# Gated graph network on one core: nodes in runs of 128, adjacency and first x loaded in parts

## What was changed

Node n of an entry now lies on partition n mod 128, in run n div 128 (before, partition n div 4, place n mod 4). The adjacency comes in four loads of 128 rows, each with a semaphore of its own, and each is turned into one bank as soon as it is there; its copy goes to a quarter of the columns of all four parts of the turned adjacency. The first x entry is loaded in two halves, and VectorE's statistics begin with the first half. The number of warming transposes goes from 23 to 16. The aggregation of the first slot waits for all four high parts before its first pass, and its passes are in another order.

```diff
-        x_v = x.rearrange("(g s) (p m) d -> g s p m d", s=SETS, m=M)
-        out_v = out.rearrange("(g s) (p m) d -> g s p m d", s=SETS, m=M)
+        x_v = x.rearrange("(g s) (m p) d -> g s p m d", s=SETS, m=M)
+        out_v = out.rearrange("(g s) (m p) d -> g s p m d", s=SETS, m=M)
...
-        WARMING = 23
+        WARMING = 16
...
         def prep_parts(i):
-            name, m = PREP[i]
+            name, k = PREP[i]
             if name == "adj":
-                return adjT_hi[:, m, :], adjT_lo[:, m, :]
+                rows = slice(k * P, (k + 1) * P)
+                return adjT_hi[:, :, rows], adjT_lo[:, :, rows]
...
+        def prep_bank(i):
+            ps = bank[PREP_BANK[i]][:, :]
+            return ps.rearrange("p (m n) -> p m n", m=M) if PREP[i][0] == "adj" else ps
...  SyncE
-            load_x(0, 0)
-            sp.dma_start(adj_rows[:, :, :], adj.rearrange("(q k) n -> q k n", k=M)).then_inc(adj_loaded, 16)
+            halves = [parts_of_bank(t) for t in range(2)]
+            sp.dma_start(x_in[0][:, halves[0], :], x_v[0, 0][:, halves[0], :]).then_inc(half_loaded, 16)
+            sp.dma_start(x_in[0][:, halves[1], :], x_v[0, 0][:, halves[1], :]).then_inc(x_loaded[0], 16)
+            adj_by_rows = adj.rearrange("(k q) n -> k q n", k=M)
+            for k in range(M):
+                sp.dma_start(adj_rows[:, k, :], adj_by_rows[k]).then_inc(adj_loaded[k], 16)
...  TensorE, prepare
-                    if m == 0:
-                        pe.wait_ge(adj_loaded, 16)
-                    cols = adj_rows[:, :, :].rearrange("q k (p m) -> q k m p", m=M)
-                    for k in range(M):
-                        last = pe.transpose(dst[:, k * P:(k + 1) * P], cols[:, k, m, :], ident[:, :])
+                    pe.wait_ge(adj_loaded[k], 16)
+                    for m in range(M):
+                        cols = slice(m * P, (m + 1) * P)
+                        last = pe.transpose(dst[:, cols], adj_rows[:, k, cols], ident[:, :])
...  TensorE, aggregate_first
+                pe.wait_ge(prep_hi, M)
                 for t in range(2):
                     pe.wait_ge(first_hi, t + 1)
-                    pe.wait_ge(prep_hi, 2 * t + 2)
                     one_pass(t, hn_hi, adjT_hi)
+                for t in range(2):
                     pe.wait_ge(first_lo, t + 1)
                     one_pass(t, hn_lo, adjT_hi)
-                    pe.wait_ge(prep_lo, 2 * t + 2)
+                prepare(M)
+                pe.wait_ge(prep_lo, M)
+                for t in range(2):
                     one_pass(t, hn_hi, adjT_lo)
-                    if t == 0:
-                        prepare(4)
...  TensorE, opening
-            prepare(0)
-            prepare(1)
-            turn_first(0)
-            prepare(2)
-            turn_first(1)
-            prepare(3)
+            for k in range(M):
+                prepare(k)
+            for t in range(2):
+                turn_first(t)
...  ScalarE, opening
-            split_half(0, 0, 0)
             prepare(0)
             prepare(1)
-            split_half(0, 0, 1)
+            split_half(0, 0, 0)
             prepare(2)
             prepare(3)
+            split_half(0, 0, 1)
...  VectorE, statistics_by_halves
-                dve.wait_ge(x_loaded[0], 16)
+                dve.wait_ge(half_loaded, 16)
                 dve.bn_stats(stats[:, 0, :], x_in[0][:, 0, :])
...
+                dve.wait_ge(x_loaded[0], 16)
                 dve.bn_stats(stats[:, 2, :], x_in[0][:, 2, :])
```

More of the change, by code:

```diff
@@ L111, in gated_graph_network @@
         pool_passed, dve_passed, sp_passed = sem("pool_passed"), sem("dve_passed"), sem("sp_passed")
-        adj_loaded = sem("adj_loaded")
+        adj_loaded = [sem(f"adj{k}_loaded") for k in range(M)]
+        half_loaded = sem("half_loaded")
         w_loaded = {n: sem(f"{n}_loaded") for n in w_rows}
@@ L118, in gated_graph_network @@
         out_stored = [sem(f"out_stored{s}") for s in range(SETS)]
-        x_v = x.rearrange("(g s) (p m) d -> g s p m d", s=SETS, m=M)
-        out_v = out.rearrange("(g s) (p m) d -> g s p m d", s=SETS, m=M)
-        PREP = [("adj", m) for m in range(M)] + [(n, 0) for n in ("u3", "w4", "w3", "w5", "u5")]
+        x_v = x.rearrange("(g s) (m p) d -> g s p m d", s=SETS, m=M)
+        out_v = out.rearrange("(g s) (m p) d -> g s p m d", s=SETS, m=M)
+        PREP = [("adj", k) for k in range(M)] + [(n, 0) for n in ("u3", "w4", "w3", "w5", "u5")]
         PREP_BANK = [4, 5, 6, 7, 4, 6, 7, 6, 7]
         BANK_FREE = {M: 1, M + 1: 3, M + 2: 4, M + 3: M + 2, M + 4: M + 3}
-        WARMING = 23
+        WARMING = 16
         SUMMED = ["w4", "w3", "w5"]
@@ L298, in _ @@
                              allow_slow_non_contiguous=True).then_inc(bias_loaded, 16)
+            sp.wait_ge(half_loaded, 16)
             for s in range(SETS):
@@ L557, in prepare @@
                 act.wait_ge(prep_turned, i + 1)
-                copy(prep_parts(i)[0], bank[PREP_BANK[i]][:, :]).then_inc(prep_hi, 1)
+                copy(prep_parts(i)[0], prep_bank(i)).then_inc(prep_hi, 1)
             def slot(p, j, opening, last):
@@ L732, in prepare @@
                 hi, lo = prep_parts(i)
-                low(lo, bank[PREP_BANK[i]][:, :], hi).then_inc(prep_lo, 1)
+                low(lo, prep_bank(i), hi).then_inc(prep_lo, 1)
             def take_hidden(p, j):
```

## The program it belongs to

```python
# x (16, 512, 256), adj (512, 512), f32; D = 256, T = 3
h = relu(layernorm(x))
for _ in range(3):
    a  = einsum('nm,bmd->bnd', adj, h)          # adj is in_mat and out_mat
    av = concatenate([a, a], axis=-1)
    z  = sigmoid(av @ w3.T + w3_b + h @ u3.T + u3_b)
    r  = sigmoid(av @ w4.T + w4_b + h @ u3.T + u3_b)
    hv = tanh(av @ w5.T + w5_b + (r * h) @ u5.T + u5_b)
    h  = (1 - z) * h + z * hv
return x + h
```

## The kernel as it stood

| | |
|---|---|
| median of three runs | 934.31 us |
| profiled execution: its own time | 934.48 us |
| profiled execution: span | 932.6 us |
| TensorE matmul busy | 926.1 us (99%) |
| VectorE busy | 705.3 us (76%) |
| ScalarE busy | 492.5 us (53%) |
| share of the chain that ended last: TensorE | 98% |
| share of the same chain: load of the adjacency | 1% |
| first x entry landed | 4.24 us |
| adjacency landed | 6.77 us |

### Its profile

One profiled execution on the slowest core, in us unless ns is written; L12 is line 12 of the kernel. 1 busy time (PEld: TensorE's weight loads), 2 busy tenths in 40 slices (PEclk: granted clock), 3 DMA queues, 4 the chain that ended last, 5 costly groups with the idle time before them and its releaser, 6 DMA issues.

```text
span 932.6 us, 11954 instructions
## 1 busy us (share of the span) xinstructions
PE 926.1 (99%) x4107; PEld 767.3 (82%) x4107; DVE 705.3 (76%) x1244; ACT 492.5 (53%) x812; POOL 23.8 (3%) x27
## 2 busy tenths in 40 slices
PE   9999999999999999999999999999999999999997
PEld 8888888888888888888888888888888888888886
DVE  6878877678777787778877688766887579866765
ACT  5555455555654455555654555545555555555543
POOL 3000000000000000000000000000000000000000
PEclk9999999999999999999999999999999999999999
DMA  6221332213322233232232322313233222331112
GB/s 226 91 91 50 124 143 91 90 67 134 113 90 102 77 113 112 90 113 89 90 135 87 116 76 104 135 71 109 90 112 135 70 87 90 135 121 60 46 46 91
DMA packets 55503, 93.55 MB, mean 100 GB/s; under 512 B 7232, under 2 KB 40512, under 8 KB 55360
## 3 DMA queue, kind: packets, MB, share of 16 engines
q1 hardware_dynamic: 55488, 93.35, 27.9%
HBM read 44.05 MB, written 40.89 MB: 91 GB/s over the span
## 4 chain that ended last, share of the span: by engine, by line
PE 98%; DMA 1%; DVE 0%; ACT 0%; issue 0%; SPq 0%; DVEq 0%
PE bank L353 97%; DMA adj_rows<-in_adj 1%; PE bank L415 1%; PE bank L388 0%; PE bank L399 0%; DVE h_last L756 0%; DVE cand L754 0%; DVE x_out L762 0%; PE bank L366 0%; ACT cand L634 0%; PE bank L375 0%; SPq L219 0%; DVEq L753 0%
## 5 line engine op out<-in xcount | busy, mean ns | idle before, releaser
L827 DVE TENSOR_TENSOR rh<-r_buf,hf 128x512 f32<-128x512 f32 x96 | 65.7, 691 | 131.7 <-ACT r_buf L591 131.7
L353 PE MATMUL bank<-adjT_hi,hn_hi 128*128 128x512 f32 x376 | 146.3, 389 | 0.0
L353 PE MATMUL bank<-adjT_lo,hn_hi 128*128 128x512 f32 x376 | 146.3, 389 | 0.0
L353 PE MATMUL bank<-adjT_hi,hn_lo 128*128 128x512 f32 x376 | 146.3, 389 | 0.0
L615 ACT ACTIVATE cand<-bank,gate_bias 128x512 f32<-128x512 f32 x94 | 64.9, 690 | 98.0 <-PE bank L353 97.9
L514 ACT ACTIVATE a_hi<-bank 128x512 fp32r<-128x512 f32 x96 | 56.7, 592 | 109.8 <-PE bank L353 108.9
L591 ACT ACTIVATE r_buf<-bank,gate_bias 128x512 f32<-128x512 f32 x96 | 66.2, 690 | 68.7 <-PE bank L353 68.7
L645 DVE TENSOR_TENSOR a_lo<-bank,a_hi 128x512 fp32r<-128x512 f32 x96 | 65.5, 683 | 43.1 <-ACT a_hi L514 43.1
L514 ACT ACTIVATE u_kept<-bank 128x512 f32<-128x512 f32 x96 | 57.5, 599 | 72.9 <-PE bank L353 72.9
L769 DVE TENSOR_TENSOR cand<-z_buf,cand 128x512 f32<-128x512 f32 x94 | 63.0, 670 | 26.7 <-ACT cand L615 26.6
L353 PEld LDWEIGHTS bank<-adjT_lo,hn_hi 128*128 128x128 f32 x376 | 70.6, 188 | 14.7
(11 more groups left out here) (106 smaller groups left out, 1861.9 us busy)
## 6 DMA issues: line engine op xcount, KB each, us to landing
h_bounce<-h_blocks SPq DMA_DIRECT2D x47, 512.0 KB, 2.6
h_nodes<-h_bounce SPq DMA_DIRECT2D x188, 128.0 KB, 2.8
x_in<-in_x SPq DMA_DIRECT2D x16, 512.0 KB, 4.3
x_out<-x_in SPq DMA_DIRECT2D x16, 512.0 KB, 2.8
f_bounce<-f_blocks SPq DMA_DIRECT2D x15, 512.0 KB, 2.6
f_feats<-f_bounce SPq DMA_DIRECT2D x60, 128.0 KB, 2.8
out<-x_out SPq DMA_DIRECT2D x14, 512.0 KB, 2.7
w_rows<-in_L_gnn_w_w SPq DMA_DIRECT2D x3, 512.0 KB, 8.3
```

The source lines that it names most:

```text
L353: last = pe.matmul(dst[:, :], w, m, start=start and i == 0, stop=stop and i == len(passes) - 1, skip_group_check=onto)
L827: dve.tensor_tensor(rh[:, c, :], r_buf[:, c, :], hf[s][:, c, :], ALU.mult).then_inc(rh_ready, 1)
```

## Expected

TensorE was taken to bound the body, and the adjacency's load until 6.77 us, then TensorE, the opening. A gain of 0.6 us there less 0.1 for VectorE's later splits took 934.3 to 933.8 us, range 932.8 to 935.2 us.

## On the chip

The kernel needs nearly the same time, 0.14% more.

| | before | after |
|---|---|---|
| median | 934.43 us (20 runs) | 935.93 us (20 runs) |
| lowest to highest | 934.10 to 935.01 | 934.36 to 937.06 |
| profiled execution, its own time / span | 934.48 / 932.6 us | 935.70 / 933.9 us |
| half of x / all of x landed | – / 4.24 us | 3.52 / by 4.47 us |
| adjacency landed | 6.77 us, all of it | its quarters at 6.39, 7.3, 7.9 and 8.5 us |

The ratio after to before is 1.0014, 95% interval 1.0008 to 1.0021: slower by about 1.5 us, or 0.16% of the medians. The single times also scatter over 2.7 us where those of before scattered over 0.9 us.

A forecast was written before the change was run, and what follows sets the result against it.

The forecast's parts named there:

- the sign: Whole kernel: faster, from 934.3 to 933.8 us; chance of faster by over 0.2% 0.06, of within 0.2% 0.87.
- Landing times: Opening: the adjacency's quarters land at about 5.2, 5.9, 6.5 and 7.1 us, the first just as 16 warmings end.
- The step to the fast pace: Opening: TensorE changes to full rate near 7.1 us; if that stays, seven warmings turned into real turns save 0.77 us.
- ScalarE's copies as the new bound: Opening: four copies of 0.53 us behind the second quarter; TensorE starts near 9.3 instead of 9.88 us, gain 0.6 us.
- Nothing in the body: Body: 1 KB pieces in x's loads and stores meet a TensorE that never waits for them, so zero.
- The way to the other side: Opening: late quarters, TensorE waiting, full rate some 4 us later, net about 2 us: 936.3 us; over 0.2% slower 0.07.

## Review

### Why the prediction was wrong

The prediction was 933.8 us with a range up to 935.2; the measured median is 935.93 us. That the change would lie within 0.2% was right (0.16%), and the sign was wrong.

The main cause of the slower time is the splitting of the first x load in two. It pushes the adjacency from second to third place in the queue, the transfers all but pause from 3.7 to 4.8 us, and the adjacency's first quarter lands at 6.39 us, 1.2 us after the 16 warming transposes have ended. With x put back into one load, and all else of the change kept, the kernel took 933.85 us, 2.1 us less. With x split alone, in the old kernel, it took 938.74 us, 4.3 us more than before; there TensorE stood still long enough for its clock to fall.

- **Landing times: the step that failed.** The prediction placed the adjacency's quarters at 5.2, 5.9, 6.5 and 7.1 us from the old landings (x at 4.24, all of the adjacency at 6.77 us), as if the stream kept its rate whatever the number of loads. They came at 6.39, 7.3, 7.9 and 8.5 us, 1.2 to 1.4 us later. With x in one load they came at 5.17, 6.0, 7.0 and 7.6 us, and TensorE went from its last warming at 5.21 us straight into the first: the estimate was good for the queue of the old kernel. There the first quarter was 0.05 us ahead of the end of the warmings, which is luck as much as reckoning.
- **The step to the fast pace.** Near the start a transpose takes about 0.21 us, later about 0.11. The prediction read the step between the two at 7.1 us and let it stay there "if that moment stays". In the kernel before it came at 6.72 us, by the trace's first record of the granted clock; in the changed kernel at 10.42 us, and all sixteen turns of the adjacency went at the slow pace. It is not a fixed moment: with 23 warmings in the changed kernel it came at 4.36 us, with x in one load at 6.75 us. As long as TensorE's filler lasts until the real operands land, a step within it costs nothing; with less filler a late step falls on real work. In the old kernel with only the warmings cut to 16, four of eleven runs took 1.5 us more and seven took nothing more, which fits this. It would also explain the changed kernel's scatter of 2.7 us, but only one of its executions was profiled, so that isn't shown.
- **The division of the 1.5 us.** With 23 warmings the changed kernel took 935.07 us. That suggests some 0.8 us for the pace and 0.7 us for quarters that are late even then, since ScalarE's four copies behind the second quarter ended at 10.17 us. The intervals of the two kernels overlap, so the division is not certain.
- **ScalarE's copies as the new bound, first pass near 9.3 us, gain 0.6 us.** Right as a mechanism, where the load is on time: with x in one load the first pass started at 9.21 us behind those copies. The time was then 933.85 us, 0.5 us below the kernel before, with an interval (0.9988 to 1.0007) that doesn't rule out no gain. In the changed kernel itself TensorE, at the slow pace, was later than the copies.
- **Nothing in the body, whatever the 1 KB pieces do.** Right: 922.7 us from the first pass to the end of the span, before and after.
- **Statistics with the first half.** They began 0.7 us earlier (3.52 for 4.24 us), and nothing came of it: the normalised x waits for ScalarE behind the first adjacency copies.
- **The way to the other side.** The prediction named it: late quarters, TensorE standing still, a step some 4 us later, 936.3 us. It is what happened, with the step 3.7 us later and a median of 935.93 us; its chance of 0.07 for over 0.2% was for that size, but the range stopped at 935.2 us and so left the milder form out.

### What to carry to other kernels

Splitting a load to begin work on its first part changes the place of every load behind it; in this opening the adjacency's place counted for more than its bytes, so the load that ends the longest wait belongs among the first two, and what is gained by the split (0.7 us of statistics here) must lie on the chain. Filler work that keeps TensorE busy until its first real operand should be cut only by what the landing of that operand allows in a trace of the new kernel. When single times scatter more after a change, look for an event whose moment differs from run to run before explaining the median.

### What the runs showed of the hardware

- **The third load.** In five kernels two loads of 256 KB (the halves of x, or a half of x and a quarter of the adjacency) stood first in the queue. There the DMA engines moved 29 to 201 GB/s from 4.0 to 4.5 us (442 in the kernel before) and 156 to 332 from 4.5 to 5.0 us, though the third load had been issued at 1.67 to 1.76 us; the very first load, issued at 0.75 us, moved data before 2.0 us. With 512 KB first the gap is nearly covered (266 GB/s). Why a third load comes into flow so late wasn't found.
- **Complete with the slowest part.** With x split in the old kernel, the stretches from 4.5 us to the adjacency's landing at 9.06 sum to about 1.5 MB (for 4.5 to 9.0: 0.5 us times 2,975 GB/s in all), but the adjacency is 1.05 MB. So other loads moved beside it, and its sixteen semaphore increments came between 6.83 and 9.06 us; in the kernel before they came between 6.28 and 6.77 us. By the Trainium skill, page "DMA: Bandwidth & Descriptors", section "Queues, rings and completion order", one copy is split over up to 16 rings and completion isn't first in, first out for an issuing engine. The trace agrees in so far as the sixteen parts of one load end up to 2.2 us apart.
- **Two paces, and a record that begins late.** At the start a transpose took 0.21 us, later 0.11 us, while the rows of the granted clock say 1.00 throughout. By durations these are the two levels, 1.2 and 2.4 GHz. The trace's records of the clock begin only with the step up (at 6.72 us in the kernel before), and the rows show 1.00 for the time ahead of the first record; in all eight profiles the durations change where that record begins or, if TensorE stood still there, with the first transposes behind it. Where the clock falls again the rows do show it: with x split in the old kernel it was 0.50 from about 8.0 us on, 2.3 us after TensorE's last warming, at 0.21 us a transpose, until 14.9 us. With the adjacency in one load in the changed kernel it fell at 9.3 us, 4.1 us after the last warming.
- **The moment of the step.** TensorE began at 1.54 us with the same 16 warmings in all eight profiles, and the step came at very different times:

| kernel | step, us | what TensorE did then |
|---|---|---|
| changed, 23 warmings | 4.36 | warming |
| before, x in two loads | 4.63 | warming |
| before, 16 warmings | 5.18 | last warming |
| changed, adjacency in one load | 5.86 | stood still since 5.20 |
| changed, first quarter second in the queue | 6.61 | stood still since 6.07 |
| before | 6.72 | just behind its 23 warmings |
| changed, x in one load | 6.75 | turned the adjacency, no pause |
| changed | 10.42 | turned x, after a pause from 5.22 to 6.44 |

By the Trainium skill, page "TensorE: Matmul & The Clock Gate", section "What's actually happening", the number of slow matmuls varies from run to run with the phase of a free-running monitor. That agrees with the five profiles in which TensorE had worked without a pause until the step (from 4.36 to 6.75 us), and with the two groups 1.5 us apart in the old kernel with 16 warmings. That the pause was what made 10.42 us possible is likely, since no profile without one has a step later than 6.75 us, but one profile doesn't show it.
